# Experts' down projection: one float32 product replaced by float32r products of high and low parts

**Trace summary.** How to read it: one execution, slowest core, us unless ns; L and a number is a source line. 1 busy time by engine, 2 the same in 40 slices (tenths; PEclk the granted TensorE clock), 3 DMA queues, 4 the chain that set the end, 5 groups by cost and what they waited for, 6 DMA issues and landing times.

```text
span 121.6 us, 2777 instructions; the slowest of 8 cores (120.2 to 121.6 us)
## 1 busy us (share of the span) xinstructions
PE 113.8 (94%) x967; PEld 82.4 (68%) x967; DVE 82.5 (68%) x201; ACT 77.2 (63%) x192; POOL 55.0 (45%) x97
## 2 busy tenths in 40 slices
PE   5999999799798999999999999899999999999990
PEld 2345667555477877777776763777888888888880
DVE  0765998676974658998987543475688877888321
ACT  4265899997993266378448731673977678774420
POOL 5660599989803027999999798300000000000000
PEclk9999999999999999999999999999999999999999
DMA  3899999999999999999999999810000000000001
GB/s 104 182 308 315 320 357 294 364 328 309 317 355 313 352 326 327 306 334 338 340 325 354 336 342 335 297 67 0 8 0 0 0 0 0 0 0 5 0 0 43
DMA packets 6493, 25.23 MB, mean 207 GB/s; under 512 B 720, under 2 KB 1616, under 8 KB 6224
## 3 DMA queue, kind: packets, MB, share of 16 engines
q1 hardware_dynamic: 6192, 24.89, 62.8%
q10 hardware_dynamic: 288, 0.16, 0.5%
HBM read 24.92 MB, written 0.13 MB: 206 GB/s over the span
## 4 chain that ended last, share of the span: by engine, by line
PE 72%; DMA 9%; POOL 8%; DVE 4%; issue 2%; ACT 1%; SPq 1%; DVEq 0%
PE pair_bank L1311 19%; PE pair_bank L1336 11%; PE pair_bank L916 10%; DMA w_raw<-w 9%; PE pair_bank L913 7%; PE pair_bank L1229 4%; PE pair_bank L1241 4%; PE pair_bank L1256 3%; PE pair_bank L1325 3%; PE pair_bank L931 2%; PE pair_bank L1186 2%; POOL mout L593 2%; PE pair_bank L1204 2%; POOL mout L588 2%; POOL mout L597 1%
## 5 line engine op out<-in xcount | busy, mean ns | idle before, releaser
L1597 DVE TENSOR_TENSOR act_u<-silu,pair_bank 128x256 f32<-128x256 f32 x16 | 6.7, 420 | 9.0 <-ACT silu L881 8.2
L881 ACT ACTIVATE silu<-pair_bank,rstd 128x256 f32<-128x256 f32 (+1 forms) x17 | 7.8, 464 | 6.9 <-PE pair_bank L1311 6.8
L661 POOL TENSOR_TENSOR own_cos<-own_cos,partner_sin 128x384 f32<-128x384 f32 x8 | 8.0, 1000 | 7.3 <-DVE partner_sin L1539 7.2
L820 ACT ACTIVATE probs_all<-pair_bank,lneg 128x256 f32<-128x256 f32 x16 | 7.5, 471 | 3.9 <-DVE lneg L1543 3.8
L981 PE MATMUL pair_bank<-filler 128*128 128x512 bf16 x24 | 8.5, 521 | 1.3 <-POOL filler L547 1.3
L891 ACT COPY actT<-pair_bank 128x256 f32<-128x256 f32 x16 | 6.0, 374 | 4.6 <-PE pair_bank L1325 3.6
L449 POOL TENSOR_TENSOR own_low<-own_quads,w_high 128x256 fp32r<-128x256 f32 x12 | 8.5, 729 | 0.0
L748 ACT ACTIVATE probs_all<-masked,negmax 128x256 f32<-128x256 f32 x16 | 6.8, 497 | 1.8 <-DVE negmax L1410 1.4
L667 POOL TENSOR_SCALAR probs_all<-probs_all,linv 128x256 f32<-128x256 f32 x16 | 7.5, 479 | 1.0 <-DVE linv L1549 1.0
L1555 DVE COPY probsT_all<-pair_bank 128x512 f32<-128x512 f32 x8 | 5.5, 688 | 2.6 <-PE pair_bank L1241 2.6
L1600 DVE TENSOR_TENSOR act_w<-act_u,comb 128x256 f32<-128x256 f32 x16 | 6.8, 425 | 0.5
(11 more groups left out here) (257 smaller groups left out, 328.1 us busy)
## 6 DMA issues: line engine op xcount, KB each, us to landing
fold_raw<-experts SPq DMA_DIRECT2D x6, 768.0 KB, 24.2
fold_raw<-fold_w SPq DMA_DIRECT2D x8, 512.0 KB, 16.8
query_raw<-query_w SPq DMA_DIRECT2D x8, 448.0 KB, 18.1
own_quads<-experts SPq DMA_DIRECT2D x4, 768.0 KB, 19.4
query_raw<-experts SPq DMA_DIRECT2D x4, 768.0 KB, 25.6
w_raw<-w SPq DMA_DIRECT2D x2, 1024.0 KB, 11.9
w_raw<-experts SPq DMA_DIRECT2D x2, 768.0 KB, 21.5
par<-params SPq DMA_DIRECT2D x1, 640.0 KB, 17.1
```

What stands on the lines that cost most here:

```text
L661: nc.gpsimd.tensor_tensor(own_cos[p % 2][:], own_cos[p % 2][:], partner_sin[p % 2][:], ALU.add).then_inc(roped, 1)
L820: last = nc.scalar.activation(probs[p % 4][:, j], pair_bank[scores_pair(p)][:, j, 0:T], ACT.Exp, bias=lneg[:, h:h + 1], accum_out=lsum[:, ...
L881: nc.scalar.activation(silu[n % 2][:, 0:w], bank[n % 4][:, 0:w], ACT.Silu, scale=rstd[:]).then_inc(silu_done, 1)
```

**Timings so far.**

| what | value |
|---|---|
| time, median of 3 runs | 123.07 us (122.64 to 123.33) |
| profiled execution | 123.41 us, span of its slowest core 121.6 us |
| granted TensorE clock, all cores | 1.00 of full speed |
| PE busy over the span | 113.8 us (94%) |
| DVE / ACT / POOL busy over the span | 82.5 / 77.2 / 55.0 us |
| 96 to 112 us: PE / DVE / ACT / POOL busy, of 16.00 us | 16.00 / 12.95 / 11.63 / 0.00 us |
| two transposes of a quad, in the chain | 0.22 us |

**Computes.**

```python
# E = 64 experts, I = 64, H = 256, top 8; per core 128 tokens
logits = h @ router_w.T
comb   = normalised top-8 of softmax(logits), 0 elsewhere     # (tokens, 64)
for e in range(64):
    g, u = split(h @ gate_up_proj[e].T)                       # 64 + 64 columns
    out += comb[:, e] * ((silu(g) * u) @ down_proj[e].T)      # 256 columns
x = x + tanh(g_ffn[1]) * (out + shared_expert(h))
```

**Modification.** The down product becomes float32r as well. GpSimd, after its last work for the fourth block's norm, splits each quad's down weights into high and low parts (a copy to float32r, then a subtraction, 128x512 each), into four slots that lie where the latent attention's probabilities were; it waits for the down product four quads back. ScalarE's copy out of PSUM now writes the high part of the turned activations, and VectorE subtracts it from PSUM to make the low part, after the multiplications of the next step and before its split of gate and up weights. TensorE multiplies the high activations by high and low weights side by side in one 512-column product, whose halves land in the two halves of bank 7, and the low activations by the high weights in a 256-column product; this twice per quad. The first quad's first product and the last quad's are made as two 256-column ones. The last quad goes to bank 6, and VectorE adds three parts to x at the end instead of one.

```diff
+            for q in range(QUADS):                                    # GpSimd
+                g.wait_ge(e_in[q], 16)
+                if q >= DOWN_SLOTS:
+                    g.wait_ge(down_done, q - DOWN_SLOTS + 2)
+                own(nc.gpsimd.tensor_scalar(down_part(q, 0), down_raw(q), 1.0, 0.0, ALU.mult, ALU.add))
+                nc.gpsimd.tensor_tensor(down_part(q, 1), down_raw(q), down_part(q, 0).bitcast(F32), ALU.subtract
+                                        ).then_inc(d_parts_ready, 1)
...
-                    nc.scalar.copy(actT[n % 2][:].rearrange("p c t -> p (c t)"), src[:, 0:2 * P]).then_inc(actT_sb, 1)
+                    nc.scalar.copy(actT_hi[n % 2][:].rearrange("p c t -> p (c t)"), src[:, 0:2 * P]).then_inc(actT_sb, 1)
...
+                    if n >= 3:                                        # TensorE, turn_act
+                        pe.wait_ge(act_lo_ready, n - 2)
...
-                for c in range(2):
-                    at = GW + c * D
-                    last = nc.tensor.matmul(acc, actT[n % 2][:, c], quad(n - 1)[:, at:at + D], start=False,
-                                            stop=(n == QUADS and c == 1))
+                q = n - 1
+                pe.wait_ge(d_parts_ready, q + 1)
+                if q == QUADS - 1:
+                    acc = bank[6][:, 0:D]
+                for c in range(2):
+                    high = actT_hi[n % 2][:, c]
+                    if q == QUADS - 1 or q == 0 and c == 0:
+                        for part in range(2):
+                            dst = bank[7][:, D:2 * D] if part and q == 0 else acc
+                            nc.tensor.matmul(dst, high, down_part(q, part)[:, c], start=(q > 0 and c == part == 0), stop=False)
+                    else:
+                        both = down_parts[:, q % DOWN_SLOTS, c].rearrange("p h d -> p (h d)")
+                        nc.tensor.matmul(bank[7][:, 0:2 * D], high, both, start=False, stop=False)
+                pe.wait_ge(act_lo_ready, n)
+                for c in range(2):
+                    last = nc.tensor.matmul(acc, actT_lo[n % 2][:, c], down_part(q, 0)[:, c], start=False,
+                                            stop=(q >= QUADS - 2 and c == 1))
                 last.then_inc(down_done, 1)
...
+            def split_act(n):                                         # VectorE
+                dve.wait_ge(actT_sb, n + 1)
+                if n >= 3:
+                    dve.wait_ge(down_done, n - 1)
+                nc.vector.tensor_tensor(actT_lo[n % 2][:].rearrange("p c t -> p (c t)"), bank[4 + n % 2][:, 0:2 * P],
+                                        actT_hi[n % 2][:].rearrange("p c t -> p (c t)").bitcast(F32), ALU.subtract
+                                        ).then_inc(act_lo_ready, 1)
...
             for n in range(QUADS + 1):
                 weigh(n)
+                if n >= 2:
+                    split_act(n - 1)
                 if n in SPLIT_AT:
                     dve.wait_ge(e_hi_ready, 2 * (SPLIT_AT[n] + 1))
                     split_low(nc.vector, SPLIT_AT[n], 0, GW).then_inc(e_lo_dve, 1)
+            split_act(QUADS)
+            dve.wait_ge(down_done, QUADS)
+            for part in range(2):
+                own(nc.vector.scalar_tensor_tensor(out=x_sb[:], in0=bank[7][:, part * D:(part + 1) * D], scalar=tg[:, 3:4],
+                                                   in1=x_sb[:], op0=ALU.mult, op1=ALU.add))
             dve.wait_ge(down_done, QUADS + 1)
-            nc.vector.scalar_tensor_tensor(out=x_sb[:], in0=bank[7][:, 0:D], scalar=tg[:, 3:4], in1=x_sb[:],
+            nc.vector.scalar_tensor_tensor(out=x_sb[:], in0=bank[6][:, 0:D], scalar=tg[:, 3:4], in1=x_sb[:],
                                            op0=ALU.mult, op1=ALU.add).then_inc(x4_done, 1)
```

**Predicted.** TensorE was taken to bound the experts' loop. Down products -2.0 us, VectorE's nearly full quads +0.5 and the longer end +0.3 sum to -1.2 us, giving 121.9 us, range 120.8 to 123.3.

**Effect.** The edit cost 4.7% of the run time.

The changed kernel takes 128.81 us (median, 128.52 to 128.94) against 122.89 us for the one before on the same chip: a ratio of 1.0473, 95% interval 1.0435 to 1.0511. It is slower by 4.7%.

A forecast was written before the change was run, and what follows sets the result against it.

The forecast's parts named there:

- Where the chain runs before: Experts' loop: TensorE bounds it, 2.49 us a quad, with the down part on the path, so its saving reaches the end.
- The saving on TensorE: Down part of each quad: 0.73 us instead of 0.86, saving 0.13 us a quad, about 2 us over 15 quads.
- The fear that a weight load: Down products of 256 columns: if the 0.19 us load cannot hide, the part takes 0.85 us and nothing is saved.
- VectorE, forecast to lose 0.05 us a quad: Eleven quads that VectorE splits: nearly full with the added 0.42 us subtraction, it costs 0.5 us in all.
- GpSimd, forecast at 1.91 us a quad and not to bind: Splitting of down weights: 0.62 + 1.29 us a quad, below the period, starting some quads ahead, so no loss.
- The end, forecast at 0.3 us more: After the last products: two more VectorE additions of 0.48 us partly stick out, costing 0.3 us.
- The rival that was named: Loop and end: weight loads eat the saving, VectorE delays TensorE 0.1 us a quad, 124.3 us; slower by over 0.5%: 0.18.

**Why the prediction was wrong.**

The change makes the kernel 4.7% slower (128.81 against 122.89 us), where 121.9 us was forecast, because GpSimd's new splitting of the down weights and VectorE's operations with two SBUF inputs held each other up instead of running side by side. With the splitting cut to one quad the changed kernel took 120.81 us (a single time); with nothing but the splitting added, the kernel before became slower by 4.9% (interval 4.1 to 5.8%).

- **Where the chain runs before: right.** TensorE bounded the loop, 2.49 us a quad, and the down product lay on the path. That its saving would reach the end failed, as the path moved to VectorE and GpSimd.
- **The saving on TensorE: right in kind, somewhat small.** Forecast were 0.73 us for the new down part, 0.13 us less than before. With the splitting cut to one quad, so that GpSimd was silent in the loop, it measured 0.46 + 0.24 = 0.70 us and a quad took 2.32 us, 0.17 us less than 2.49. The fear that a weight load on record at 0.19 us could not hide under a 256-column product was empty: two such products take 0.24 us.
- **VectorE, forecast to lose 0.05 us a quad: it loses nothing by its own load.** Its four operations fit in 2.25 us when GpSimd is silent, and TensorE then waits for none of them in the loop. Removing the added subtraction from the changed kernel bought nothing (128.92 us).
- **GpSimd, forecast at 1.91 us a quad and not to bind: this is the step that failed.** Both durations were right alone (0.62 and 1.29 us), and 1.91 us is below the period. But the sum took each engine's durations as independent of the other's. In the changed kernel VectorE's split of gate and up weights takes 1.98 us instead of 1.22, and ends 1.09 us behind GpSimd's subtraction; GpSimd's copy takes 1.59 us instead of 0.62, and ends 0.48 us behind that split. So the quad is a ring: VectorE's two multiplications (the first reads PSUM and is not held, the second needs its result) end 0.78 us behind a split, GpSimd's subtraction 1.15 us behind the multiplications, and the next split 1.09 us behind the subtraction, 3.02 us in all, longer than TensorE's 2.32. With the subtraction replaced by a second copy, which ends 0.48 us behind the multiplications, the same ring gives 2.33 us, and that kernel took 121.33 us (a single time). The Trainium skill has the rule: its page "SBUF — State Buffer", section "Who interferes with whom", says that a VectorE instruction with two SBUF inputs contends with a GpSimd instruction that reads SBUF, that the shared port pair is an exclusive lock, and that issue order decides which of the two blocks. The trace agrees: a multiplication that met a running subtraction ended 0.28 us behind it while the subtraction kept its 1.28 us, and operations of VectorE with one input in PSUM kept their 0.41 and 0.42 us throughout.
- **The end, forecast at 0.3 us more: smaller.** From the start of the last transposes to the end of the last addition it is 2.47 us before and 2.58 us after. Four VectorE operations now follow each other there, where the chain before had 1.74 us of float32 products and one addition.
- **The rival that was named** (weight loads eat the saving, VectorE, full, holds TensorE back by 0.1 us a quad, 124.3 us) had the right engine on the path, for the wrong reason and at a seventh of the size: the quad is held at 3.03 us, 0.7 us above what TensorE needs. Its own terms, 0.1 us on each of the eleven quads that VectorE splits and 0.3 us at the end, add up to 124.5 us and not to 124.3.

In the two profiled executions the last addition ends 5.7 us later (124.99 against 119.30 us). By the starts of VectorE's first multiplication: the fourth quad's comes at the same time (86.31 against 86.29 us), the fifth quad's 1.36 us later (89.58 against 88.22 us). Between them a multiplication took 1.45 us instead of 0.42 as it met GpSimd's subtraction, and the added subtraction of VectorE takes the other 0.33 us. From there to the fifteenth quad's it is 30.27 us instead of 24.72, 5.55 us more: ten periods of 3.03 instead of 2.47 us. The rest gives 1.22 us back; there VectorE has no split left and the new products are shorter, but no run takes these apart.

```profile
122.41 0.30 PE pair_bank L1347 x2
...
123.14 0.43 DVE actT_lo L1642
123.57 0.40 DVE x_sb L1656
...
123.99 0.49 DVE x_sb L1656
...
124.51 0.48 DVE x_sb L1659
```

(The end of the changed kernel's chain: after the last transposes TensorE is no longer on it.)

**What to carry to other kernels.**

Before work goes to an idle GpSimd, list the VectorE operations beside it that read two tensors from SBUF, and follow the ring that they form with GpSimd's operations instead of comparing each engine's sum with the period: here 1.91 us on one engine and 2.25 us on the other, each below 2.32 us, made 3.03 us together. A profile counts the waiting as busy time (VectorE 15.79 of 16.00 us, nearly no idle time), so compare the mean duration of the same operation in both traces first. Where the work on GpSimd cannot be left out, make it short: with the subtraction replaced by a second copy, about half as long (which leaves out the down weights' low part), the loop ran at TensorE's pace again.

**What was not expected of the hardware.**

The waiting is by whole instructions, whatever their length: a 128x256 multiplication that needs 0.42 us took 1.17, 1.42 and 1.45 us as it met a GpSimd subtraction earlier or later, and the splits of 2.3 us, seen with the low activations left out and with the splitting put beside the kernel before, are a wait of 1.2 us until the subtraction ends and 1.09 us behind it. What was held ends behind what held it by 0.13 to 0.15 us less than its own time alone: 0.28 for 0.42 us, 0.48 for 0.62, 1.07 to 1.09 for 1.22. In the changed kernel the two engines fall into a stable order with VectorE's second split in the loop and keep it, with a period of 3.00 to 3.03 us whether VectorE has three operations in the loop or four. A weight load of 128x128 is on record with 0.19 us even where two products with such loads follow each other in 0.24 us, so its record is no floor for the time between products.
